# Rotary products read from PSUM, stacked rows in three groups, loop written out, and one expert sum moved

## The edit

Four things change. (1) VectorE reads a rotary pair straight from its two PSUM banks and makes all four products in two instructions of 1024 columns, with cos and sin side by side in one tile; GpSimd then does the subtraction and the addition, and ScalarE's copy is gone. In `phase_a` the norm's scaling now precedes the first pair on VectorE, and the third query pair follows the router on TensorE. (2) The eight stack products are issued in three groups (3, 3 and 2), each with the high parts of all its rows first and then the low parts. (3) The loop over i is written out on all engines. (4) On VectorE the first expert's sum comes ahead of the low half of pair 3, and the second's ahead of that of pair 4.

```diff
-RHBANK = 5
+RHBANK = 2
-PAIRBANK = [0, 6, 4, 0, 0]
+PAIRBANK = [0, 4, 6, 0, 0]
-STACKS = 2 * HQ
+STACKS = (((0, 0), (1, 0), (2, 0)), ((3, 0), (0, 1), (1, 1)), ((2, 1), (3, 1)))
 # interleave
-    for u in range(STACKS):
+    for u, gap in enumerate((NF, NB - 1, 0)):
         order.append(("stack", u, 0))
-        order.append(body[used])
-        used += 1
+        order += body[used:used + gap]
+        used += gap
 # gpsimd a_rope
                 for p in range(start, end):
-                    pool.wait_ge(a_pair_act, 5 * b + p + 1)
-                    if p > 0:
-                        pool.wait_ge(a_ob, 5 * b + p)
-                    pool.tensor_tensor(t34[:, 0, :], rab[:, p % 2, 0, :], sin[:], ALU.mult)
-                    pool.tensor_tensor(t34[:, 1, :], rab[:, p % 2, 1, :], cos[:], ALU.mult).then_inc(pch["rope"], 1)
-                    pool.wait_ge(pch["rope"], 5 * b + p + 1)
+                    pool.wait_ge(a_prod, 5 * b + p + 1)
                     if p > 1:
                         pool.wait_ge(a_hi, 5 * b + p - 1)
                         pool.wait_ge(a_lo, 5 * b + p - 1)
-                    pool.tensor_tensor(oab[:, p % 2, 1, :], t34[:, 0, :], t34[:, 1, :], ALU.add).then_inc(a_ob, 1)
+                    t = prods[p % 2]
+                    pool.tensor_tensor(oab[:, p % 2, 0, :], t[:, 0, :], t[:, 1, :], ALU.subtract)
+                    pool.tensor_tensor(oab[:, p % 2, 1, :], t[:, 2, :], t[:, 3, :], ALU.add).then_inc(a_turned, 1)
...
             # all engines
-            with pe.Fori(1, NSEQ - 1) as i:
+            for i in range(1, NSEQ - 1):
...
             # tensor c_stacks
-                rows = slice(32 * hq, 32 * hq + 32)
-                pe.matmul(ps[:, u % 3, :], sel[rows, 2 * keys, :], chi[rows, keys, :], start=True, stop=False)
-                pe.matmul(ps[:, u % 3, :], sel[rows, 2 * keys + 1, :], clo[rows, keys, :], start=False,
-                          stop=True).then_inc(c_stack_ps, 1)
+                for bank, (hq, keys) in enumerate(STACKS[u]):
+                    rows = slice(32 * hq, 32 * hq + 32)
+                    pe.matmul(ps[:, bank, :], sel[rows, 2 * keys, :], chi[rows, keys, :], start=True, stop=False)
+                for bank, (hq, keys) in enumerate(STACKS[u]):
+                    rows = slice(32 * hq, 32 * hq + 32)
+                    last = pe.matmul(ps[:, bank, :], sel[rows, 2 * keys + 1, :], clo[rows, keys, :], start=False,
+                                     stop=True)
+                last.then_inc(c_stack_ps, 1)
...
             # tensor phase_a
-                pe.wait_ge(stats[k + "i"], 2 * n + 2)
-                a_pair(a, 3, (k, n))
-                pe.wait_ge(a_pair_act, 5 * a + 3)
+                to_channels(k, n)
                 pieces = beside_attention(k, FFN[k]["n"])[0]
                 if k == "d":
+                    pe.wait_ge(a_v, 2 * a + 2)
                     d_router(n)
+                    a_pair(a, 3)
+                    pe.wait_ge(a_prod, 5 * a + 2)
                     d_logits(n, pieces)
                 else:
                     b_router(n)
+                    a_pair(a, 3)
+                    pe.wait_ge(a_prod, 5 * a + 2)
                     for what, e, m in pieces[:2]:
                         piece(k, n, what, e, m)
+                pe.wait_ge(a_prod, 5 * a + 3)
...
             # scalar experts_and_attention
-                    elif what == "stack" and e % 2 == 0:
-                        act.wait_ge(c_stack_ps, STACKS * c + e + 1)
-                        act.activation(qst[:, e // 2, :], ps[:, e % 3, :], ACT.Copy).then_inc(c_qst, 1)
+                    elif what == "stack" and e < 2:
+                        act.wait_ge(c_stack_ps, len(STACKS) * c + e + 1)
+                        for bank, (hq, keys) in enumerate(STACKS[e]):
+                            act.activation((kst if keys else qst)[:, hq, :], ps[:, bank, :],
+                                           ACT.Copy).then_inc(c_kst if keys else c_qst, 1)
...
             # vector a_rotate
-                dve.wait_ge(a_pair_act, 5 * b + p + 1)
-                if p > 0:
-                    dve.wait_ge(a_oa, 5 * b + p)
-                dve.tensor_tensor(t12[:, 0, :], rab[:, p % 2, 0, :], cos[:], ALU.mult)
-                dve.tensor_tensor(t12[:, 1, :], rab[:, p % 2, 1, :], sin[:], ALU.mult).then_inc(a_t12, 1)
-                dve.wait_ge(a_t12, 5 * b + p + 1)
+                dve.wait_ge(a_pair_ps, 5 * b + p + 1)
                 if p >= 2:
-                    dve.wait_ge(a_hi, 5 * b + p - 1)
-                    dve.wait_ge(a_lo, 5 * b + p - 1)
-                dve.tensor_tensor(oab[:, p % 2, 0, :], t12[:, 0, :], t12[:, 1, :], ALU.subtract).then_inc(a_oa, 1)
+                    dve.wait_ge(a_turned, 5 * b + p - 1)
+                pair = ps[:, PAIRBANK[p]:PAIRBANK[p] + 2, :]
+                dve.tensor_tensor(prods[p % 2][:, 0:2, :], pair, turns[:], ALU.mult)
+                dve.tensor_tensor(prods[p % 2][:, 2:4, :], pair, turns[:, ::-1, :], ALU.mult).then_inc(a_prod, 1)
...
             # vector phase_a
                 norm_in_stats(k, n)
-                a_rotate(a, 0)
                 if k == "b":
                     dve.wait_ge(xt_ps["a"], a + 1)
                 norm_in_scale(k, n)
-                a_rotate(a, 1)
-                a_low(a, 0)
-                a_rotate(a, 2)
-                routing(k, n)
+                for p in range(NG):
+                    a_rotate(a, p)
+                    if p == 2:
+                        a_low(a, 0)
+                routing_select(k, n)
                 a_low(a, 1)
-                a_rotate(a, 3)
+                routing_weights(k, n)
+                a_rotate(a, NG)
                 a_low(a, 2)
-                a_rotate(a, 4)
-                a_low(a, 3)
                 pieces = beside_attention(k, FFN[k]["n"])[0]
-                second = pieces.index(("down", 1, 0))
+                second, third = pieces.index(("down", 1, 0)), pieces.index(("down", 2, 0))
                 for what, e, m in pieces[:second]:
                     piece(k, n, what, e, m)
+                a_low(a, 3)
+                for what, e, m in pieces[second:third]:
+                    piece(k, n, what, e, m)
                 a_low(a, 4)
-                for what, e, m in pieces[second:-NB]:
+                for what, e, m in pieces[third:-NB]:
                     piece(k, n, what, e, m)
```

More of the change, by code:

```diff
@@ L128, in sandwich_kernel @@
         wo = sb("wo", [P, H0 * D0 // P, C])
-        cos, sin = sb("cos", [P, T]), sb("sin", [P, T])
+        turns = sb("turns", [P, 2, T])
         ident, identb, maskb = sb("ident", [P, P]), sb("identb", [P, P], BF16), sb("maskb", [P, P], BF16)
@@ L164, in sandwich_kernel @@
         tmp = nc.alloc_sbuf_tensor_at("tmp", [P, NB, C], F32, offset=r_t[0])
-        t12 = sub(r_t, "t12", [P, 2, T])
-        t34 = sub(r_t, "t34", [P, 2, T])
+        prods = [sub(r_t, "prods0", [P, 4, T])]
         r_p = region(25)
@@ L171, in sandwich_kernel @@
         rh = nc.alloc_sbuf_tensor_at("rh", [P, 2, T], F32, offset=r_p[0] + 16384)
-        rab = nc.alloc_sbuf_tensor_at("rab", [P, 2, 2, T], F32, offset=r_p[0])
+        prods.append(nc.alloc_sbuf_tensor_at("prods1", [P, 4, T], F32, offset=r_p[0]))
         oab = nc.alloc_sbuf_tensor_at("oab", [P, 2, 2, T], F32, offset=r_p[0] + 8192)
@@ L211, in sandwich_kernel @@
         pch = {k: sem("pch_" + k) for k in ("ai", "ao", "bi", "bo", "ci", "co", "di", "do", "rope")}
-        a_pair_ps = sem("a_pair_ps"); a_pair_act = sem("a_pair_act"); a_t12 = sem("a_t12")
-        a_oa = sem("a_oa"); a_ob = sem("a_ob"); a_hi = sem("a_hi"); a_lo = sem("a_lo")
+        a_pair_ps = sem("a_pair_ps"); a_prod = sem("a_prod"); a_turned = sem("a_turned")
+        a_hi = sem("a_hi"); a_lo = sem("a_lo")
         a_v_ps = sem("a_v_ps"); a_v = sem("a_v")
@@ L256, in y_bank @@
             n = FFN[k]["n"]
-            parted = k == "d" and not isinstance(b, int)
+            parted = k == "d" and b < NSEQ - 2
             return YLAST if e == n - 1 or parted and e == n - 2 else YBANK
-        FIRST = (("wka", wka), ("wkb", wkb), ("wv0", wv0), ("cos", cos), ("sin", sin),
+        FIRST = (("wka", wka), ("wkb", wkb), ("wv0", wv0), ("cos", turns[:, 0]), ("sin", turns[:, 1]),
                  ("wqa", wqa), ("wqb", wqb), ("identb", identb), ("maskb", maskb))
@@ L283, in _ @@
             for name, dst in FIRST:
-                sp.dma_start(dst[:], io[name]).then_inc(s_w, 16)
+                sp.dma_start(dst if name in ("cos", "sin") else dst[:], io[name]).then_inc(s_w, 16)
             def a_rope(b):
@@ L311, in _ @@
             a_rope(1)
-            with sp.Fori(1, NSEQ - 1) as i:
+            for i in range(1, NSEQ - 1):
                 a_rope(i + 1)
@@ L398, in phase_a @@
             def phase_a(a, k, n, c):
-                a_rope(a, 0, 1)
                 norm_scale(k + "i", n)
-                a_rope(a, 1, 3)
+                a_rope(a, 0, NG)
                 routing(k, n)
```

(60 more changed lines are left out.)

## The program it belongs to

```python
x = x + _layernorm(_L0_attn_ref(_layernorm(x), Wq, Wk, Wv, Wo))      # block a
x = x + _layernorm(_L0_ffn_ref(_layernorm(x), ...))                  # block b
x = x + _layernorm(_L1_attn_ref(_layernorm(x), w_Q, w_K, w_V))       # block c
x = x + _layernorm(_L1_ffn_ref(_layernorm(x), ...))                  # block d
# a: 16 query heads, 4 key heads of 64, causal, with rotary positions:
#    x1, x2 = x[..., ::2], x[..., 1::2]
#    concatenate([x1 * cos - x2 * sin, x1 * sin + x2 * cos])
# b: shared expert + 8 experts (128 -> 512 -> 128, tanh Gelu), top 2 by softmax of a linear router
# c: 16 heads of 8, no mask;  d: 4 experts, exact Gelu, top 2, router with a hidden layer of 256
```

## Baseline

| | before |
|---|---|
| median of 3 runs | 2246.77 us (2235.68 to 2247.55) |
| profiled execution | 2245.09 us, span 2243.4 us |
| PE busy | 2011.2 us (90%) |
| DVE busy | 1395.7 us (62%) |
| ACT busy | 1162.5 us (52%) |
| POOL busy | 340.4 us (15%) |
| mean granted TensorE clock | 0.931 of full speed |
| chain that ended last, by engine | PE 66%, DVE 17%, issue 8%, ACT 4%, POOL 2%, DMA 2% |

### Profiler output for the unedited kernel

One profiled execution on the slowest core, in us unless ns is written; L12 is line 12 of the kernel. 1 busy time (PEld: TensorE's weight loads), 2 busy tenths in 40 slices (PEclk: granted clock), 3 DMA queues, 4 the chain that ended last, 5 costly groups with the idle time before them and its releaser, 6 DMA issues.

```text
span 2243.4 us, 35532 instructions
## 1 busy us (share of the span) xinstructions
PE 2011.2 (90%) x12224; PEld 1247.6 (56%) x12224; DVE 1395.7 (62%) x3153; ACT 1162.5 (52%) x2150; POOL 340.4 (15%) x441
## 2 busy tenths in 40 slices
PE   3979999989999899989989899998999989998786
PEld 1646766456564565626656366554766456663434
DVE  5854666388473884657746587557766388573633
ACT  2734653648326573366634666355753647436162
POOL 5031010040101401032010311005010040101001
PEclk7989999989899899999989999899999989999688
DMA  5706000052000610007000160002400042000000
GB/s 144 231 24 188 1 6 1 1 149 59 12 1 1 174 34 11 1 11 197 2 11 1 37 171 6 6 1 78 130 7 6 1 133 74 6 1 1 1 5 5
DMA packets 44819, 108.21 MB, mean 48 GB/s; under 512 B 6077, under 2 KB 7114, under 8 KB 44106
## 3 DMA queue, kind: packets, MB, share of 16 engines
q1 hardware_dynamic: 43946, 103.55, 16.2%
q0 software_dynamic: 672, 2.10, 0.3%
HBM read 61.59 MB, written 44.04 MB: 47 GB/s over the span
## 4 chain that ended last, share of the span: by engine, by line
PE 66%; DVE 17%; issue 8%; ACT 4%; POOL 2%; DMA 2%; DVEq 0%; ACTq 0%; POOLq 0%; SPq 0%
PE ps L684 17%; PE ps L676 12%; PE ps L507 6%; PE ps L516 6%; PE ps L492 4%; ACT pt L901 3%; PE ps L647 3%; PE ps L493 3%; DVE nm L1146 3%; PE ps L526 3%; PE ps L607 3%; DVE t L1076 2%; PE ps L631 2%; PE ps L490 1%; DVE pb L1103 1%
## 5 line engine op out<-in xcount | busy, mean ns | idle before, releaser
L911 ACT ACTIVATE hid<-ps,f0b 128x512 f32<-128x512 f32 x288 | 197.0, 687 | 351.3 <-PE ps L676 312.5
L1146 DVE TENSOR_REDUCE nm<-ps 128x4 f32<-128x2048 f32 x128 | 293.2, 2291 | 94.9 <-PE ps L607 94.9
L865 ACT ACTIVATE pb<-ps,nm 128x128 f32<-128x128 f32 (+3 forms) x512 | 268.3, 531 | 124.0 <-DVE nm L1094 123.7
L684 PEld LDWEIGHTS ps<-f0w,hid 128*128 128x128 f32 x2304 | 281.1, 197 | 50.5 <-issue 49.7
L684 PE MATMUL ps<-f0w,hid 128*128 128x128 f32 x2304 | 296.8, 284 | 0.7 <-DVE acc L1252 0.7
L347 POOL TENSOR_SCALAR rstd<-mv 128x2 f32<-128x2 f32 x128 | 28.0, 219 | 1714.6 <-DVE mv L1033 1714.6
L1094 DVE TENSOR_REDUCE nm<-ps 128x1 f32<-128x128 f32 (+3 forms) x512 | 234.0, 485 | 68.9 <-PE ps L493 62.0
L676 PE MATMUL ps<-xta,f0w 128*128 128x512 f32 x504 | 265.9, 648 | 10.8 <-issue 10.6
L901 ACT ACTIVATE pt<-ps 128x1024 f32<-128x1024 f32 x256 | 241.0, 1024 | 35.5 <-PE ps L635 33.0
L492 PE MATMUL ps<-ks,qs 128*128 128x128 f32 (+3 forms) x512 | 202.3, 397 | 0.0
L1252 DVE SCALAR_TENSOR_TENSOR acc<-ps,comb,acc 128x128 f32<-128x128 f32 x416 | 116.8, 343 | 122.4 <-PE ps L684 121.5
(11 more groups left out here) (155 smaller groups left out, 2935.3 us busy)
## 6 DMA issues: line engine op xcount, KB each, us to landing
qs<-rotated SPq DMA_DIRECT2D x128, 256.0 KB, 4.7
rotated<-hi SPq DMA_DIRECT2D x40, 512.0 KB, 6.2
rotated<-lo SPq DMA_DIRECT2D x40, 512.0 KB, 7.0
ks<-rotated SPq DMA_DIRECT2D x64, 256.0 KB, 6.6
f0w<-f0w SPq DMA_DIRECT2D x2, 2304.0 KB
x<-x SPq DMA_DIRECT2D x8, 256.0 KB, 2.7
f1w<-f1w SPq DMA_DIRECT2D x2, 1024.0 KB
out<-x POOLq DMA_DIRECT2D x8, 256.0 KB, 3.0
```

Source lines behind the costliest of these rows:

```text
L684: last = pe.matmul(ps[:, y_bank(k, b, e), m * P:m * P + P], hid[e % 2][:, f, m * P:m * P + P], g["w2"][:, e, f, :], start=(f == 0), stop=( ...
L865: act.activation(pb[:, h % 2, SEG[i]:SEG[i] + n], ps[:, u % 4, 0:n], ACT.Exp, bias=nm[:, u % 8:u % 8 + 1], accum_out=sums[:, h % 2, i:i + ...
L911: act.activation(hid[e % 2][:, m, :], ps[:, 4 + u % RING, :], ACT.Gelu_apprx_tanh if k == "b" else ACT.Gelu, bias=g["b1"][:, e, m:m + 1]). ...
L1146: dve.tensor_reduce(nm1[:, i, :, hq], ps[:, 0:GROUPS, :], AX_X, ALU.max, negate=True).then_inc(c_nm, 1)
```

## Forecast, written ahead of the run

TensorE was taken to set the time, busy 90% of the span. Loop 47, stacks 20, first expert's sum 15 and rotary products 10 made 92 us off 2246.8, about 2155 us; range 2120 to 2190 us.

## On the chip

New time over old: 0.9503, so faster.

The changed kernel takes 2130.22 us (median of 4 runs, 2129.44 to 2131.31) against 2241.81 us: a ratio of 0.9503, 95% interval 0.947 to 0.9536, some 112 us less.

What follows compares the result with a forecast made beforehand.

Steps and rivals of the forecast that it cites:

- Written out, all five loop-backs look like the pass behind the loop, 47 us.: Last head product to third expert: written out, all five stretches match the 47.2 us after the loop, about 47 us saved.
- The stack groups save 2.5 us a stage, ScalarE's copies eat the rest: 20 us.: TensorE's stack products: 16 rounds become 6, about 4 us per stage, 2.5 us taken for ScalarE's delayed Gelus, 20 us.
- the 1.5 us a stage that was written off to ScalarE: Stack groups: part of the 4 us per stage not counted, since ScalarE's three copies in a row delay its Gelus.
- The first expert's sum ahead of the lows: 15 us.: TensorE's 18.4 us in 7 waits for line 1252, behind rotary low halves: moving the sum ahead saves about 15 us.
- The rotary products give 1.5 us a stage, 10 us.: GpSimd no longer works while VectorE scales xn: 1.5 us in each of 7 stages, 10 us.
- the 55.9 us for the scaled xn: TensorE's wait on VectorE's scaling of xn in the kernel before, from which the rotary gain was to come.
- The feared outcome: Written-out program still fetches instructions, ScalarE eats the stack gain, rotary products hold banks: near 2265 us; chance of slower 0.03.

## Review

### Why the prediction was right or wrong

**The main cause.** Most of the 112 us is TensorE time in one stretch, from the last head product of block a to the third expert of block b. Writing out the loop and grouping the stack products together, with the rest of the kernel as it was, brought 2239 us down to 2161.5 us: 77 us of the 112. It is gained in three ways: the gaps behind the jumps are gone (10.6 us in five), the stretch has fewer rounds of small products (4.25 us each time), and it no longer runs for long at the low clock (33 us of busy time in five stretches before). The rotary step brought another 30 us (2161.5 us to 2131.3 us, the changed kernel with the expert sums in their old order; 33 us by the ratios 0.965 and 0.9501, as the two were measured beside different runs of the kernel before). The moved sums brought nothing clear of noise (2131.3 and 2130.2 us).

**"Written out, all five loop-backs look like the pass behind the loop, 47 us."** Right in kind, and nearly in size: alone it gave 41.7 us (2239.0 to 2197.3 us). But only a small part of it is the jump. These are lines of TensorE's timeline of the kernel before at one loop-back (start us, duration us, line; in brackets the idle time before and what ended it; L676 is the first expert's product, L593 a stack product):

```profile
1131.86 1.98 PE L676 MATMUL ps<-xta,f0w 128*128 128x512 f32 x4 [2.40 <-issue]
...
1144.89 0.50 PE L593 MATMUL ps<-chi,sel 32*128 32x512 f32 x1 [1.58 <-DVE kst L1141]
```

And the clock in windows of 4 us of the same kernel, first around these lines, then around the loop-back before it (length, busy us and count of PE, PEld, DVE, ACT, POOL, granted clock, DMA share, GB/s):

```profile
1130.00:1134.00 4.00, 2.14 (x8) 1.19 (x8) 0.45 (x1) 1.72 (x3) 0.62 (x1) 1.00 0.03 8
...
1142.00:1146.00 4.00, 2.42 (x10) 1.04 (x9) 1.29 (x2) 1.35 (x3) 0.60 (x1) 1.00 0.02 6
...
1150.00:1154.00 4.00, 4.00 (x15) 2.75 (x15) 0.59 (x1) 0.60 (x1) 0.00 (x0) 0.50 0.00 0
```

```profile
862.00:866.00 4.00, 2.40 (x4) 1.16 (x5) 0.34 (x1) 1.94 (x3) 0.52 (x1) 0.79 0.03 8
866.00:870.00 4.00, 4.00 (x12) 2.51 (x11) 1.51 (x8) 0.77 (x2) 0.00 (x0) 0.50 0.00 0
```

In the first case TensorE idled 2.40 us after the jump and 1.58 us more for a copy by VectorE, which had itself stood idle for 3.42 us put down to issue; then TensorE's clock stood at 0.50 of full speed (1.2 GHz) for about 17 us, though it was busy nearly all of that time. Such a second wait (1.5 to 1.6 us) came behind three of the five loop-backs, and about 17, 17 and 10 us at the low clock followed it. In the second case there was no second wait: the clock fell directly behind the jump, ahead of the first stack product (873.19 us), for about 7 us. It did so at three of the five, for 3 to 7 us. The Trainium skill, page "TensorE: Matmul & The Clock Gate", section "What's actually happening", says that the clock is granted by how busy TensorE has been; the rows above agree, with TensorE busy for 2.1 to 2.4 of 4 us in the slices ahead of a fall or around it.

The five stretches with a loop-back were 9.4 us longer on average than the one behind the loop, 47 us in all. 33 us of this is busy time, the same 236 products at the low clock (258.9 us in five against 45.2 us in the one); 14 us is idle time, of which the gaps put down to issue are 10.6 us and the second waits 4.7 us.

The prediction's sum treated the loop and the stacks as two independent terms. They are not. With the stacks grouped but the loop kept, the gaps were still 10.0 us, but the second wait was gone, the clock stayed at full speed (2.4 GHz) in all five stretches of the profiled execution, and the kernel took 2178.9 us. Writing out is thus worth 41.7 us with single stacks, 16 to 17 us with grouped ones and 11.5 us in the fully changed kernel (2141.7 us with the loop put back). The size of the loop term is right only if the loop is taken first.

Grouped stacks do not by themselves keep the clock up behind a jump. In the changed kernel with the loop put back on TensorE alone it fell directly behind the jump at four of five loop-backs, as here, where a product group that takes 1.96 us at full clock took 3.67 us:

```profile
828.47 3.67 PE L672 MATMUL ps<-xta,f0w 128*128 128x512 f32 x4 [2.13 <-issue]
```

What every kernel with grouped stacks lacks is the second wait and the long slow stretch behind it. As an estimate from the lengths and granted clocks of the five stretches, TensorE spent 72 us of them at the low clock in the kernel before, 18 us in the changed kernel with all engines looped, 21 us with TensorE alone looped, and none with only the stacks grouped. Whether the missing second wait or the denser work did it, and why the clock falls behind one jump and not behind the next of the same kernel, no run separates.

**"The stack groups save 2.5 us a stage, ScalarE's copies eat the rest: 20 us."** The mechanism was right, the size too small. The step that failed is the 1.5 us a stage that was written off to ScalarE. At equal clock the stretch fell from 47.2 to 43.0 us, 4.25 us in each of eight stages, 34 us; written out, the grouping measured 35.7 us (2197.3 to 2161.5 us), and with the loop kept 63.9 us (2242.8 to 2178.9 us), as it also takes away most of the slow clock behind the loop-backs. Three products with 32 rows on different row strips took TensorE 0.34 us from start to next start (824.41 to 824.75 us), against 0.33 us for one alone in the kernel before (873.19 to the next product at 873.52 us), so ten rounds fewer are 3.3 us. The rest fits, as an estimate, the five changes fewer between small and large products: a pair of expert products took 1.05 us from start to next start between two stacks (1942.27 to 1943.32 us) and 0.86 us among products of its own size (1126.25 to 1127.11 us). And the changed kernel has no wait of TensorE for the copies of the groups, the cost for which the 1.5 us were set aside. The Trainium skill, same page, section "Why this matters for your kernels", states that such products run concurrently, four of them 3.07 times as fast; here it is three in the time of one.

**"The first expert's sum ahead of the lows: 15 us."** Wrong. That a wait ends last on TensorE does not make it worth its length when another chain arrives just behind it. With the old order in the changed kernel TensorE waits 24.4 us for the sums and the time is 2131.3 us; with the new order 13.8 us of waits for query rows, 4.3 us at the transposes and 4.5 us at another expert stand in its place, and the time is 2130.2 us. The six stretches from the end of attention c to the last head product took 964.6 us with the old order and 964.1 us with the new. The chain of waits of the changed kernel shows what paces the stage here:

```profile
961.09 10.10 DMA rotated<-lo
...
973.47 6.96 DMA rotated<-lo
...
980.52 1.07 ACT hi L848
...
981.61 1.23 DVE lo L1077
...
983.07 2.18 ACT pb L858 x8
```

The high and low halves have two buffers; the high half of the last pair waits until the low half two pairs earlier is in DRAM, and on ScalarE and VectorE the last pair comes ahead of the first maximum and exponential of the attention. With the old order of the sums ScalarE stood idle ahead of the same high half for 6.87 us, until the low half was in DRAM, with the new one for 5.88 us. TensorE reaches the scores early and then waits for query rows and for the first normalised probabilities instead. Whether more buffers for the halves would free the 15 us was not tried.

**"The rotary products give 1.5 us a stage, 10 us."** Right in direction, three times too small: 30 us. The step that failed is the choice of the wait. The prediction counted on the 55.9 us for the scaled xn, of which 45.2 us are still there; it left out a wait just ahead of it, of TensorE's third query pair for the norm's statistics, which is gone:

```profile
PE ps L462 <- DVE mv L1033: 19.8, 6, 3.3
```

Behind both waits stands VectorE, and what was undersized is how much it was slowed while GpSimd's two-input products ran. The prediction named only the scaling of xn; the same GpSimd work also ran during the output norm of block c just ahead of it. VectorE's timeline of the written-out kernel with grouped stacks, rotary step still old (zt and x belong to the output norm of block c, xn to the next norm):

```profile
959.23 2.52 DVE L1070 TENSOR_SCALAR zt<-zt,mv,rstd 128x128 f32<-128x128 f32 x2
961.78 1.50 DVE L1073 TENSOR_TENSOR x<-x,zt 128x256 f32<-128x256 f32 x1
...
967.01 4.11 DVE L1056 TENSOR_SCALAR xn<-x,mv,rstd 128x128 f32<-128x128 f32 x4
```

Meanwhile GpSimd ran the two products and the sum of a rotary pair from 959.13 to 963.00 us, and those of the next pair from 966.92 us. The same steps in the changed kernel, where GpSimd's part of the rotary step starts at 948.03 us, behind them:

```profile
940.97 0.60 DVE L1057 TENSOR_SCALAR zt<-zt,mv,rstd 128x128 f32<-128x128 f32 x2
941.60 0.43 DVE L1060 TENSOR_TENSOR x<-x,zt 128x256 f32<-128x256 f32 x1
...
944.10 0.60 DVE L1043 TENSOR_SCALAR xn<-x,mv,rstd 128x128 f32<-128x128 f32 x2 [0.48 <-POOL rstd L348]
945.09 0.60 DVE L1043 TENSOR_SCALAR xn<-x,mv,rstd 128x128 f32<-128x128 f32 x2 [0.39 <-POOL rstd L348]
```

No scaling of xn took more than 348 ns in the changed kernel, against 1420 ns. From TensorE's transposes of the output of attention c to the first router product of block d went 20.5 us with the old step (952.84 to 973.37 us) and 12.4 us now (934.58 to 946.96 us), 8.1 us less. TensorE does the third query pair behind that point instead of inside the wait, 3.0 us there, and then waits 0.6 us for the routing weights and 1.2 us for the query rows, so that of the 8.1 us the whole stage kept 3.7 us (164.4 to 160.7 us, mean of six). Six such stages gave 22 us and the first two sequences 12 us; 3 us went back elsewhere. The run that separates the rotary step from the rest keeps its three sides together: products from PSUM, fewer GpSimd instructions, and the norm ahead of the first pair; their shares stay open. So does, strictly, that GpSimd is the cause: the slow VectorE instructions and GpSimd's products go together in every row read, but no run moves GpSimd alone.

**The sum.** 47 + 20 + 15 + 10 = 92 us against 42 + 36 + 1 + 30 = 109 us by the runs (from 2239.0 us, what the kernel before took beside them; 112 us from 2241.8 us): two terms too small, one too large, and one nearly right that would have been 17 us or less had it been taken last, with the grouping then at 64 us. That the total came within 20 us is partly luck: the 15 us for the sum, which brought nothing clear of noise, stood in for part of the 36 us by which the other two were too small. The feared outcome, a written-out program held up by the fetching of instructions, did not come: no wait on TensorE is put down to issue in it.

### What to carry to other kernels

Price a gap on TensorE with the clock behind it: compare the same stretch with and without the gap and read its granted clock, and do not add terms that change the same stretch: here the same loop was worth 41.7 us alone and 16 to 17 us once the small products behind it were grouped. Before a wait is booked as a gain, look for the chain that arrives next; if it is a round trip through DRAM just behind, the wait only moves. And when VectorE instructions of one form have two durations, see what GpSimd does beside them: starting GpSimd later and letting VectorE read from PSUM, here done together, shortened norms that nobody had touched.

### What the runs showed of the hardware

The loop-back left TensorE idle 1.7 to 2.4 us each time, whether all engines jumped (9.3 us in five) or TensorE alone (10.4 us in five), and the kernels took 2141.7 and 2142.0 us. The stretches away from the loop-back hardly changed: the `phase_a` stretch took 164.8 us in the loop and 164.4 us with the loop alone written out (means of six).

The gaps go with transfers of instructions. The two queues that the trace calls instruction queues moved 112 and 89 packets in the kernel before, 97 and 56 with the loop written out, and 112 and 54 in the changed kernel with TensorE alone looped: looping TensorE brings 15 packets, three for each loop-back. In 4 us around each loop-back of the kernel before (860 to 864 us is one) each queue moved at least one packet; at the same place behind the loop (1936 to 1940 us) neither did. So instructions are fetched at each loop-back, as the prediction's worst case had it; but the written-out program fetches too and none of its TensorE waits is put down to issue. That the gap behind the jump is TensorE waiting for just these packets is likely and not shown.

VectorE's products with an operand in PSUM were not slowed by GpSimd at all. Instructions on the tiles of the rotary step, before and then after (count, then least, median and longest ns):

```profile
L1076 DVE TENSOR_TENSOR t<-rab,sin x40: 683/1753/1772, 17.3 to 1835.4; 128x512 f32<-128x512 f32 x40
```

```profile
L1069 DVE TENSOR_TENSOR prods<-ps,turns x40: 1210/1216/1226, 15.6 to 1723.4; 128x1024 f32<-128x1024 f32 x40
```

Both operands in SBUF: 683 ns at least and 1753 ns in the median, with GpSimd's products running beside most of them. One operand in PSUM, twice the columns: 1226 ns at most, though GpSimd ran its own two-input additions in the same microseconds. The Trainium skill, page "SBUF — State Buffer", section "SBUF: two separate sides", says that VectorE and GpSimd take turns on a shared port pair, which a VectorE instruction needs with two SBUF inputs or in a two-port mode; the trace agrees for two SBUF inputs. The scaling of xn, one SBUF tensor as input, reached 1420 ns for a piece that takes 342 ns in the median, which would need the two-port mode; no row shows the mode.
